# First operands of VectorE's pair sums and lookups read from a PSUM bank instead of SBUF

## The diff under test

`iota`, the first 8 half-heads' top scores and their indices as float32 get places in columns 128 to 437 of PSUM bank E0, beside the identity. `iota` is copied there once. In each turn one copy moves the first half's scores to PSUM ahead of the score sums, and the one cast of all indices is split into a cast of the first half into PSUM and a cast of the second half into SBUF. The five score sums, the five index sums and the 120 lookups of a turn then read their first operand from PSUM, and the second operand, and the lookups' pointer scalar, from SBUF as before.

```diff
--- before.py
+++ after.py
@@ -194,7 +194,6 @@
     m.identf = sb("identf", [64, 64])
     m.identb = sb("identb", [64, 64])
     m.identrep = sb("identrep", [64, SH, SL])
-    m.iota = sb("iota", [128, CAND])
     m.hoff = sb("hoff", [128, HEADS, TOPK])
     m.eps = sb("eps", [128, 1])
     m.one = sb("one", [128, 1])
@@ -230,7 +229,7 @@
     m.sims = sb("sims", [128, 16, KEYS])
     m.top = sb("top", [128, 16, TOPK])
     m.topi = sb("topi", [128, 16, TOPK], U32)
-    m.idxf = sb("idxf", [128, 2, HEADS, TOPK])
+    m.idxf_second = sb("idxf_second", [128, HEADS, TOPK])
     m.cs = sb("cs", [128, HEADS, CAND])
     m.ci = sb("ci", [128, HEADS, CAND])
     m.fin = sb("fin", [128, HEADS, TOPK])
@@ -304,6 +303,9 @@
     for_name = lambda name: ctx.enter_context(nc.psum_tensor(name, [128, 512], F32))
     m.A0, m.E0, m.G0 = for_name("A0"), for_name("E0"), for_name("G0")
     m.eye = m.E0[:, 0:128]
+    m.top_first = m.E0[:, 128:256].rearrange("p (h k) -> p h k", h=HEADS)
+    m.idxf_first = m.E0[:, 256:384].rearrange("p (h k) -> p h k", h=HEADS)
+    m.iota = m.E0[:, 384:384 + CAND]
     m.C0, m.C1 = for_name("C0"), for_name("C1")
     m.D0, m.D1, m.D2 = for_name("D0"), for_name("D1"), for_name("D2")
     return m
@@ -345,7 +347,7 @@
                                      base=0, pattern=[[-GD, GH]], channel_multiplier=1))
             const(pool.affine_select(out=m.headmask[:, :], in_=m.headmask[:, :], compare_op=ALU.is_ge, fill=0.0,
                                      base=GD - 1, pattern=[[GD, GH]], channel_multiplier=-1))
-            const(pool.iota(m.iota[:, :], pattern=[[1, CAND]], base=0, channel_multiplier=0,
+            const(pool.iota(m.junk[:, 0, :], pattern=[[1, CAND]], base=0, channel_multiplier=0,
                             allow_small_or_imprecise_dtypes=True))
             const(pool.iota(m.hoff[:, :, :], pattern=[[NK_HEAD, HEADS], [0, TOPK]], base=0, channel_multiplier=0,
                             allow_small_or_imprecise_dtypes=True))
@@ -1110,13 +1112,15 @@
                         second_half(two)
                 if slot == 33:
                     chain.ready()
-                    pairs(m.cs[:, :, :], m.top[:, 0:HEADS, :], m.top[:, HEADS:16, :])
+                    step(dve.tensor_copy(m.top_first, m.top[:, 0:HEADS, :]))
+                    pairs(m.cs[:, :, :], m.top_first, m.top[:, HEADS:16, :])
                 if slot == 34:
 
-                    step(dve.tensor_copy(m.idxf[:, :, :, :].rearrange("p a h k -> p (a h) k"), m.topi[:, :, :]))
-                    step(dve.scalar_tensor_tensor(out=m.idxf[:, 1, :, :], in0=m.idxf[:, 1, :, :], scalar=float(KEYS),
+                    dve.tensor_copy(m.idxf_first, m.topi[:, 0:HEADS, :])
+                    step(dve.tensor_copy(m.idxf_second[:, :, :], m.topi[:, HEADS:16, :]))
+                    step(dve.scalar_tensor_tensor(out=m.idxf_second[:, :, :], in0=m.idxf_second[:, :, :], scalar=float(KEYS),
                                                   in1=m.hoff[:, :, :], op0=ALU.mult, op1=ALU.add))
-                    pairs(m.ci[:, :, :], m.idxf[:, 0, :, :], m.idxf[:, 1, :, :])
+                    pairs(m.ci[:, :, :], m.idxf_first, m.idxf_second[:, :, :])
                 if slot == FINAL - 1:
 
                     chain.ready()
@@ -1140,7 +1144,7 @@
                     for h, k in looked_up[part - 1::FINAL_SLOTS - 1] if part else ():
                         chain.ready(JUNK - 1)
                         chain.did(dve.scalar_tensor_tensor(
-                            out=m.junk[:, chain.n % JUNK, :], in0=m.iota[:, :], scalar=m.posf[:, h % 2, k:k + 1],
+                            out=m.junk[:, chain.n % JUNK, :], in0=m.iota, scalar=m.posf[:, h % 2, k:k + 1],
                             in1=m.ci[:, h, :], op0=ALU.is_equal, op1=ALU.mult,
                             accum_out=m.chosen[:, h, k:k + 1]))
                 if slot == FINAL + HEADS // 2 * FINAL_SLOTS:
@@ -1397,6 +1401,7 @@
                 step(dve.tensor_copy(m.hand_g[:, :, :], m.hand_a[:, :, :]))
             if fold:
                 step(dve.tensor_copy(m.eye, m.ident[:, :]))
+                step(dve.tensor_copy(m.iota, m.junk[:, 0, :]))
             for slot in range(SLOTS):
                 if do_g:
                     diagonals(slot)
```

## The computation

```python
sim = jnp.einsum('pbnhd,pkhd->pbnhk', q, pk_keys)          # p = 2 key halves, 8 heads, 128 keys
scores, idx = jax.lax.top_k(sim, 16)
index = idx[0][..., :, None] + (idx[1] * 128)[..., None, :]
score = scores[0][..., :, None] + scores[1][..., None, :]
final_scores, pk_idx = jax.lax.top_k(score.reshape(b, n, 8, 256), 16)
final_indices = jnp.take_along_axis(index.reshape(b, n, 8, 256), pk_idx, axis=-1)
kv_scores = softmax(final_scores)
k = jnp.einsum('bnhk,bnhkd->bnhd', kv_scores, keys_table[ind])    # ind = final_indices + head offset
v = jnp.einsum('bnhk,bnhkd->bnhd', kv_scores, values_table[ind])
```

## Where the time went without the edit

| | |
|---|---|
| time, median of 3 runs | 10240.54 us (10239.84 to 10242.67) |
| profiled execution | 10244.74 us, span 10243.0 us |
| GpSimd (POOL) busy | 7533.8 us (74%), 7891 instructions |
| VectorE (DVE) busy | 7120.0 us (70%), 37711 instructions |
| TensorE (PE) busy | 7641.5 us (75%), 39808 instructions |
| ScalarE (ACT) busy | 2651.3 us (26%) |
| granted TensorE clock, mean | 0.857 |

### Its profile

The page is one execution under the profiler, slowest core; times in us unless marked ns, Lnnn a source line. Parts: engine busy times, 40 slices in busy tenths (PEclk is TensorE's granted clock), DMA queues, the critical chain, the costliest instruction groups (busy, mean ns, idle before and its releaser), DMA issues. The chain is left out here.

```text
span 10243.0 us, 225542 instructions
## 1 busy us (share of the span) xinstructions
PE 7641.5 (75%) x39808; PEld 6038.6 (59%) x39808; DVE 7120.0 (70%) x37711; ACT 2651.3 (26%) x7819; POOL 7533.8 (74%) x7891
## 2 busy tenths in 40 slices
PE   4777777777777777777777777777777777777777
PEld 3565656656555655566556566665655665565655
DVE  5667777677677676676776776767767767767663
ACT  0222222222222222222222222222222222222223
POOL 5777777777777777777777777777777777777773
PEclk8888888888888888888888888888888888888887
DMA  3433333333333333333333333333333333333331
GB/s 104 111 111 110 110 110 110 110 110 110 111 110 110 110 110 110 110 109 110 110 110 110 111 110 111 110 110 110 110 110 110 110 111 111 110 110 111 110 109 48
DMA packets 498558, 1110.89 MB, mean 108 GB/s; under 512 B 171200, under 2 KB 244928, under 8 KB 496896
## 3 DMA queue, kind: packets, MB, share of 16 engines
q0 software_dynamic: 377856, 1032.30, 35.6%
q1 hardware_dynamic: 82368, 47.44, 1.8%
q10 hardware_dynamic: 36864, 18.95, 0.8%
HBM read 1093.81 MB, written 4.19 MB: 107 GB/s over the span
## 5 line engine op out<-in xcount | busy, mean ns | idle before, releaser
L427 POOL DMA_INDIRECT ring<-table,idx_g x7144 | 6835.6, 957 | 2277.4 <-issue 2128.8
L499 PE MATMUL G<-ring,diag 128*128 128x256 f32 x15744 | 4276.2, 423 | 677.8 <-ACT kv_g L770 581.3
L499 PEld LDWEIGHTS G<-ring,diag 128*128 128x128 f32 x15744 | 3227.8, 213 | 1411.7 <-issue 817.2
L1186 DVE TENSOR_TENSOR diag<-E,w_g 128x512 f32<-128x512 f32 x2048 | 1393.8, 683 | 903.0 <-PE G L499 867.1
L1142 DVE SCALAR_TENSOR_TENSOR junk<-iota,posf,ci 128x54 f32<-128x54 f32 x7680 | 1583.9, 270 | 6.9
L427 POOL DMA_INDIRECT ring<-table,idx_l x704 | 669.9, 952 | 214.7 <-issue 189.1
L841 ACT ACTIVATE catt<-catt,cnm 128x128 f32<-128x128 f32 x1024 | 395.8, 388 | 1036.3 <-DVE cnm L1256 871.8
L1142 DVE DVE_READ_ACCUMULATOR junk<-iota,posf,ci 128x1 f32 x7680 | 608.7, 79 | 0.0
L714 PE MATMUL G<-rows,diag 128*128 128x256 f32 x640 | 278.7, 617 | 289.1 <-PEq L1432 289.1
L487 PE MATMUL A<-wsim,hand_a 128*128 128x512 f32 x512 | 305.8, 682 | 229.1 <-DVEq L1107 171.7
L460 PE MATMUL A<-ident,ah 128*128 128x128 f32 x128 | 51.5, 403 | 520.7 <-DVE ah L1028 520.7
(11 more groups left out here) (257 smaller groups left out, 11519.3 us busy)
## 6 DMA issues: line engine op xcount, KB each, us to landing
rows<-table SPq DMA_DIRECT2D x22528, 1.0 KB
rows<-table ACTq DMA_DIRECT2D x18432, 1.0 KB
ring<-table,idx_g POOLq DMA_INDIRECT x7144
ring<-table,idx_l POOLq DMA_INDIRECT x704
params_sb<-params SPq DMA_DIRECT2D x1, 6010.0 KB, 17.5
ax<-x SPq DMA_DIRECT2D x64, 64.0 KB, 2.3
aadj<-adj SPq DMA_DIRECT2D x64, 64.0 KB, 2.2
cadj<-adj SPq DMA_DIRECT2D x64, 64.0 KB
```

Source lines behind the costliest of these rows:

```text
L427: pool.indirect_dma_start(out=m.ring[:, n % RING, k, :], out_offset=None, in_=dram["table"], in_offset=bass.IndirectOffsetOnAxis(ap=column ...
L499: last = pe.matmul(m.G0[:, 0:ROW], m.diag[:, groups_before(h, r) % DIAGS, k, :], m.ring[:, n % RING, k, :], start=(opens and k == 0), stop ...
L1186: dve.tensor_tensor(m.diag[:, n % DIAGS, :, :], over(m.eye, 128, GROUP, 128, 1), over(m.w_g[:, at:at + GROUP], 128, GROUP, 128, 2), ALU.mult)\
```

## Expected

GpSimd's gathers and VectorE share the limit, VectorE setting the turn boundary by a little. Lookups 0.35 us shorter against copies of 0.4 us, partly absorbed, net 0.1 us a turn less, 6 us in all: 10234 us, range 10190 to 10270.

## Timing with the edit

New time over old: 0.9971, so close to no change.

The changed kernel took 10213.3 us (median of eight runs; 10192.98 to 10230.54) against 10240.19 us (median of eight): 27 us less, a ratio of 0.9971 with an interval of 0.9960 to 0.9982. The profiled execution, with a span of 10228.8 us, is the slowest of the eight.

What follows compares the result with a forecast made beforehand.

Steps and rivals of the forecast that it cites:

- VectorE's end sets the boundary of a turn: At the turn boundary GpSimd waits for VectorE's index copy, 108.0 us in all; a VectorE microsecond there moves most turns.
- the operand's place by itself changes nothing: In the lookups, a first operand in PSUM should cost the same: 351 ns measured against 344 ns from the SBUF slope.
- The lookups' term: On VectorE, 8 lookups a turn freed of collisions with gathers, 0.045 us each, save 0.35 us a turn.
- The copies' term: On VectorE, an added copy with a wait and a second cast cost 0.4 us a turn, part absorbed before waits.
- gathers have little to give: On GpSimd, gathers can hardly get shorter: their median is 949 ns, 7 ns above the least.

## Looking back

### Why the prediction was right, and where its sum was not

The forecast was 10234 us, within 10190 to 10270 us: 6 us less than before, from two terms that nearly cancelled, lookups 0.35 us a turn shorter and copies 0.4 us a turn longer with a part absorbed. The 10213.3 us fell into its range, and the changed kernel and the kernel before, measured once more, gave the same ratio (0.9970). Yet the gain was 27 us and not 6, and a time faster by over 0.2%, which came, had been given less (0.35) than one within 0.2% (0.42). The range of 80 us is wide against terms of 22 and 26 us.

**Main cause.** The lookups became 0.52 us a turn shorter (198.9 against 194.0 ns from one to the next, 107 times a turn), and the copies that this needed cost nearly nothing. More than half of the 0.52 us, about 0.3 us, came from lookups that no longer collide with the gathers. Before, 394 of 7680 lookups took over 280 ns, up to 341 ns, each with a gather starting 31 to 93 ns behind its own start; with the first operand in PSUM none did. The Trainium skill, page "SBUF — State Buffer", section "Who interferes with whom", says that a VectorE instruction with two SBUF inputs contends with a GpSimd instruction that reads SBUF, and one with at most one SBUF input, outside VectorE's 2-port modes, does not. The trace agrees with it by these 394 and none. The time from the first lookup to VectorE's last instruction of a turn fell from 51.26 and 51.17 us in two traces to 50.87 and 50.88 us: 0.34 us x 64 turns = 22 of the 27 us. The lookups alone from PSUM made the kernel 15 us faster (ratio 0.9988, 0.9979 to 0.9997).

**That VectorE's end sets the boundary of a turn: right.** With one copy of 0.59 us a turn added behind the last lookup the changed kernel went from 0.9971 to 1.0030 of the time before, although the gathers stayed short. GpSimd's own gain (957 to 952 ns a gather, 33 us) went at least in part into a longer wait for VectorE's index copy, 136.1 instead of 108.0 us (130.1 instead of 120.2 us in a second pair of traces).

**That the operand's place by itself changes nothing: nearly right.** The median lookup took 268 ns with three SBUF operands and 270 ns with the first in PSUM. But with the collisions and one long interval a turn left out, the next lookup started 194.0 ns later on average and not 195.4 ns. That is about 0.15 us a turn, some 9 us in all, which the sum put at nothing. The kernel with the lookups alone from PSUM shows 194.1 ns, the one with the pair sums alone 195.4 ns, so it goes with the lookups' operand; by what mechanism is not shown.

**The lookups' term: mis-sized.** The 0.35 us a turn were an estimate of collisions, 8 a turn at 45 ns. The trace has 11 a turn at some 27 ns, about 0.3 us, so that two errors made up for each other by luck. In all the lookups gave 0.52 us, of which the stretch to the end kept 0.34 us; VectorE's waits for other engines in it, mostly for TensorE, grew from 5.6 and 5.5 us a turn in two traces to 5.8 us in both and took up the rest.

**The copies' term: the step that failed.** Their size was right: copy plus second cast lengthened VectorE's work by about 0.45 us a turn (in the timeline, 0.31 us for the copy with its wait and 0.14 to 0.22 us for the cast). But the forecast of 0.1 us less a turn let only some 0.15 us of it be absorbed, on the reading that VectorE is nearly without idle time from the pair sums to the end of a turn. The trace of the kernel before shows, in waits of over 0.15 us each, 1.3 us a turn between the pair sums and the first lookup and 5.6 us behind it. With the pair sums alone from PSUM, copies included, the kernel was not slower (ratio 0.9992, 0.9983 to 1.0001), where the copies in full would have made it 29 us slower. They lie at 92 us of a turn, ahead of VectorE's wait for TensorE's scores, and this wait fell from 88.7 to 68.7 us (97.6 to 62.9 us in the second pair of traces). One more copy, of 0.59 us, cost about 60 us behind the lookups and about 16 us here.

**That gathers have little to give: wrong in size, not shown wrong in effect.** They gave 33 us of GpSimd's time, none of which was shown to reach the end.

**What stays open.** By the times the lookups alone give 15 us and the pair sums alone 8 us, the latter within its noise (1 us slower to 17 us faster); their sum of 23 us agrees with the 27 us within the intervals. How the gain splits beyond that is not settled, as the share of short turns differed between two traces of the same kernel (10 and 6 of 58 turns before, 12 and 15 changed) and a short turn is worth some 2 us.

### What to carry to other kernels

A small operand that is read by many short instructions can be moved for the contention alone: look at the spread of the instruction (max against median, and intervals between starts), not at its mean. Before charging the copies that such a move needs, look for the next wait for another engine behind them. Here work ahead of such a wait was nearly free, and work behind the last lookup of a turn was paid in full. Where two engines are close to the limit, time saved on one can show as a longer wait for the other.

### What was not expected of the hardware

A collision was short. The lookup that was already running when a gather started was lengthened, by 13 to 73 ns in the 394 long ones, not held for the gather's 0.95 us; the gathers beside lookups were 7 to 8 ns longer on average than with the change.

Runs of the changed kernel spread by 37 us, and follow the granted TensorE clock: of eight runs of the changed kernel the fastest, 10192.98 us, had a mean of 0.859 and the slowest, 10230.54 us, of 0.853. The stretch from 119.7 to 136.6 us of a turn, kernel before, first in a turn of 154.3 us and then in one of 157.0 us (length, busy us of each engine, PEclk, DMA share, GB/s):

```profile
5060.10:5077.00 16.90, 13.29 (x91) 12.01 (x90) 13.80 (x104) 2.83 (x7) 12.92 (x14) 1.00 0.39 110
5214.40:5231.30 16.90, 14.64 (x92) 12.99 (x91) 12.59 (x98) 2.38 (x7) 12.94 (x14) 0.93 0.39 110
```

In the short turn TensorE ran at 2.4 GHz all through this stretch; in the long one part of it was at 1.2 GHz, TensorE was busy 1.35 us longer for nearly the same instructions and VectorE did less. This holds for nearly every turn: over the two traces of each kernel the mean clock of this stretch was 0.98 to 1.00 in 42 of 43 turns under 155.6 us, and in none of the longer ones, where it averaged 0.75 to 0.78. That VectorE's work decides which kind of turn comes next would fit the single short turn left by 0.59 us of extra work behind the lookups, and a cost of 38 us measured as 60; no run isolates it.
